# A decoder layer with routed experts: biases as one-row matmuls, turns read from PSUM, a one-input epsilon sum, later reloads

## The chip, the cores and the metric

One core of a Trainium2 chip runs the whole kernel. Times are device microseconds of one execution; several executions are timed, and one more is profiled. The engines are TensorE (PE), VectorE (DVE), ScalarE (ACT), GpSimd (POOL), and SyncE (SP), whose queue issues most of the transfers.

## The reference

Input `x` is [32, 64, 128] float32 and so is the context. Three blocks follow each other, each closed by a layer norm of the sum with its input:

```python
x = _layernorm(x + attn(x, ...))       # 16 heads of 8; softmax over the 32 steps of one batch entry
x = _layernorm(x + xattn(x, ctx, ...)) # 16 heads; softmax over the axis of heads (axis=1)
x = _layernorm(x + ffn(x, ...))

# xattn
qh = (q @ Wq + bq).reshape(n, H, t, D)
kh = (k @ Wk + bk).reshape(n, H, t, D)
vh = (v @ Wv + bv).reshape(n, H, t, D)
attn = softmax(einsum('nhtd,nhsd->nhts', qh, kh) / sqrt(128), axis=1)
# ffn
shared = gelu(x @ sW1 + sb1) @ sW2 + sb2
weights = softmax(x @ gW + gb); topv, topi = top_k(weights, 3)      # of 15 experts
out = shared + sum over the three chosen experts e of topv * (gelu(x @ rW1[e] + rb1[e]) @ rW2[e] + rb2[e]) + x
```

There are 2048 tokens of width 128; all arithmetic on them is float32. The biases `bq`, `bk`, `bv` are those that the change is about.

## The kernel before

The instructions of each engine stand in an order written out by hand at the end of each engine's block; engines meet only through semaphores. The 2048 tokens are 16 groups of 128 (`g`), four quarters of four groups (`c`).

**Self-attention.** For each group: `scores(g)` on PE into bank 2 or 3, `row_max` on VectorE, `subtract_max` on PE, `exps` on ScalarE, `row_sum` on VectorE, `normalise` on POOL, `turn` (a VectorE transpose of 32x32 blocks), `weighted` on PE, `u_out` on ScalarE, `out_proj` on PE, and for a quarter `ln1_added`, `ln1_stats`, `ln1_apply` on VectorE. Two groups are in flight at a time, since the banks and most buffers are double. Between these stand the projections of the context, `proj_ctx(i)`, i = 0 to 7, even i for K and odd for V. Each is four 128-column matmuls into one bank (bank 0 for i < 4, bank 5 after). VectorE then adds the bias out of PSUM into `ctx_row` (`ctx_out`, L1290 for K, L1295 for V) and turns that row (`ctx_turned`, L1308) into `kT` or `v_turned`; PE's next projection into the bank waits for the add. ScalarE spreads the result with masks into `k_heads2` and `v_pairs`.

**Cross-attention.** x1 is transposed on PE, projected by `proj_cq(o)`, o = 0 to 3, into bank 4; VectorE adds the bias (`q_out`, L1362) and turns (`q_turned`, L1374). Then 16 pairs p run through `scores2`, `head_max`, `subtract_max2`, `exps2`, `head_sum`, `normalise2` (POOL, 1.94 us each), `weighted2`, `u2_out`. For a quarter, `o_turned`, `orow_turned`, `out_proj2`, `ln2_stats` (its last instruction, L1428, adds epsilon to the variance of four groups), `rsqrt2` on POOL, `ln2_mean`, `x2_apply`.

**Routing.** `logits`, `route_top`, `ranks`, `route_slots`, `route_gates` for each quarter; then POOL scatters every token three times to its slot in the sorted rows `x_srt` (`scatter(first, count)`, L1858, 48 indirect DMAs). Scatter n needs the slots and gate weights of quarter n // 12. The shared expert runs on PE and ScalarE beside it (`shared_in`, `shared_gelu`, `gates_turned`, `shared_out`), and `shared_result(c)` on VectorE takes it out of PSUM.

**Tile loop.** NT = 62 tiles of 128 sorted rows. SP loads tile t once tile t - 7 is out of PSUM; PE transposes (L907), multiplies by the first weights (L916), ScalarE takes the gelu (L1241), PE multiplies by the second (L925), ScalarE writes `y_tile` (L1249), a ring of NB = 8 tiles, and POOL scatters each tile to its tokens' rows in DRAM, `y_tok` (L1920, 62 indirect DMAs). ScalarE writes a place of the ring only when its scatter has landed. By tile DONE_BY = 26, 38, 50 all rows of quarters 0, 1 and 2 are scattered; `reload_y` (L345, three transfers of 256 KB) brings a quarter's rows back, in SP's queue between tile loads, where it waits for those scatters (L446). VectorE adds them (`added`), `sum_stats` and `sum_mean` make the statistics, POOL takes the roots (L1915; those of quarters 2 and 3 after the last scatter), ScalarE and VectorE apply them, and `store` sends the output, four transfers of 64 KB a quarter.

```python
RELOAD_LAG = 9
...
for c in range(NC - 1):
    if t == min(DONE_BY[c] + RELOAD_LAG, NT - 1):
        for k in range(NB):
            sp.wait_ge(s_y_scattered[k], 16 * -(-(DONE_BY[c] - k) // NB))
        reload_y(sp, c)
```

The reloads of quarters 0, 1, 2 thus stand behind the loads of tiles 35, 47 and 59.

## Time and profile before

| | us |
|---|---|
| median of three runs | 314.92 |
| the three runs | 309.01, 314.92, 316.21 |
| the profiled execution | 310.14 |
| its span on the core | 308.3 |
| busy: PE / VectorE / ScalarE / POOL | 238.8 / 208.1 / 192.0 / 183.4 |

The profiled execution is 1.84 us longer than its span; starts in the rows count from the start of the span. Busy time of POOL leaves out the issue time between two of its indirect DMAs. TensorE multiplies float32 in two instructions for each matmul, and the end of a matmul record is modelled, so the time that one holds the queue is read from its start to the next start.

### The profile page before, as it was taken

To read this page: it belongs to the slowest core of one execution; us is meant where nothing else is said; L and a number is where in the kernel's file an instruction comes from. 1 tells how busy PE (TensorE), PEld (TensorE's weight loads), DVE (VectorE), ACT (ScalarE), POOL (GpSimd) and SP (SyncE) were. 2 spreads that over 40 slices of the span, in tenths; PEclk is the share of its full clock that TensorE was granted. 3 is DMA by queue.
4 is the path that set the end of the run, shared out by engine and by line. 5 is a ranking of instruction groups with operands and counts; after the bars stand their busy time and mean duration, and the time that the engine had idled before them with its cause. 6 is when DMAs were issued, how large, how long until landed. Compare 5 with 4: busy or idle time off the path is not lost.

```text
span 308.3 us, 7030 instructions
## 1 busy us (share of the span) xinstructions
PE 238.8 (77%) x2311; PEld 181.3 (59%) x2311; DVE 208.1 (67%) x572; ACT 192.0 (62%) x423; POOL 183.4 (59%) x169
## 2 busy tenths in 40 slices
PE   1997998867897886787669999589999949995400
PEld 0676867756543542344348747486899849995300
DVE  4478999999999999999755770122555404984650
ACT  2687997729985895768365460055987715774650
POOL 4253344540276736898787777524777865777840
PEclk9999999999998897999996579979999969999955
DMA  7964411105100000494011252132343352645431
GB/s 202 404 201 88 88 20 36 36 3 159 48 2 0 2 1 20 132 374 175 12 48 55 69 147 79 45 86 78 95 118 110 87 181 77 204 117 174 145 103 43
DMA packets 38196, 31.36 MB, mean 102 GB/s; under 512 B 12960, under 2 KB 31408, under 8 KB 37776
## 3 DMA queue, kind: packets, MB, share of 16 engines
q1 hardware_dynamic: 33312, 22.65, 25.6%
q0 software_dynamic: 3520, 7.27, 6.8%
q10 hardware_dynamic: 1328, 0.99, 1.2%
q8 instruction: 19, 0.31, 0.4%
q14 instruction: 17, 0.14, 0.2%
HBM read 19.42 MB, written 11.47 MB: 100 GB/s over the span
## 4 chain that ended last, share of the span: by engine, by line
DVE 30%; PE 19%; POOL 18%; issue 17%; DMA 6%; ACT 6%; SPq 1%; POOLq 0%; ACTq 0%; DVEq 0%
POOL x_srt L1858 8%; POOL y_tok L1920 8%; DVE prob_sums L1405 5%; DVE maxes L1399 4%; PE psum L916 4%; PE psum L925 4%; DVE prob_sums L1320 2%; DMA k_heads<-x_srt 2%; DMA bias_cols<-b_col 2%; ACT q_heads L964 2%; DVE maxes L1315 1%; DVE turned_room L1331 1%; PE psum L487 1%; PE psum L599 1%; DVE x_pre L1355 1%
## 5 line engine op out<-in xcount | busy, mean ns | idle before, releaser
L1920 POOL DMA_INDIRECT y_tok<-k_heads,y_rows x62 | 61.9, 999 | 32.3 <-ACT k_heads L1249 17.2
L1858 POOL DMA_INDIRECT x_srt<-v_blocks,slot x48 | 47.4, 986 | 15.4 <-issue 15.4
L1731 DVE COPY k_heads<-psum 128x128 f32<-128x128 f32 x62 | 17.8, 287 | 41.4 <-PE psum L907 41.2
L1835 POOL TENSOR_TENSOR k_heads<-k_heads,inv_sums 128x1024 f32<-128x1024 f32 x16 | 30.9, 1940 | 24.1 <-DVE inv_sums L1410 24.0
L1241 ACT ACTIVATE k_heads<-psum,k_heads 128x128 f32<-128x128 f32 x94 | 29.4, 363 | 23.3 <-PE psum L916 19.2
L916 PE MATMUL psum<-k_heads 128*128 128x128 f32 x188 | 29.7, 281 | 0.4 <-DVE k_heads L1731 0.4
L925 PE MATMUL psum<-k_heads 128*128 128x128 f32 x188 | 29.2, 278 | 0.3 <-ACT k_heads L1241 0.3
L1823 POOL TENSOR_TENSOR probs<-probs,inv_sums 128x512 f32<-128x512 f32 x16 | 16.7, 1048 | 21.2 <-DVE inv_sums L1325 21.1
L907 PE MATMUL psum<-consts,k_heads 128*128 128x128 f32 x62 | 17.8, 287 | 12.6 <-DMA k_heads<-x_srt 12.6
L916 PEld LDWEIGHTS psum<-k_heads 128*128 128x128 f32 x188 | 25.3, 195 | 1.2 <-DVE k_heads L1731 0.6
L925 PEld LDWEIGHTS psum<-k_heads 128*128 128x128 f32 x188 | 25.2, 195 | 0.5 <-ACT k_heads L1241 0.5
L1715 DVE COPY k_heads<-expert_w 128x514 f32 x47 | 21.1, 449 | 4.1 <-issue 3.4
L620 PE MATMUL psum<-k_heads,v_pairs 128*32 128x128 f32 x256 | 17.4, 401 | 7.9 <-POOL k_heads L1835 7.9
L1249 ACT ACTIVATE k_heads<-psum,k_heads 128x128 f32<-128x128 f32 x62 | 22.9, 369 | 1.0 <-PE psum L925 1.0
L599 PE MATMUL psum<-q_heads,k_heads 64*64 64x256 f32 x256 | 19.2, 419 | 3.4 <-ACT k_heads L1051 2.2
L1051 ACT ACTIVATE k_heads<-psum 128x1024 f32<-128x1024 f32 x16 | 16.3, 1028 | 7.9 <-PE psum L607 7.9
L1241 ACT ACTIVATE k_heads<-psum,expert_w 128x128 f32<-128x128 f32 x30 | 9.5, 372 | 17.0 <-PE psum L916 16.3
L1405 DVE TENSOR_REDUCE prob_sums<-k_heads 128x64 f32<-128x1024 f32 x16 | 19.1, 1196 | 0.5 <-ACT k_heads L1051 0.5
L1399 DVE TENSOR_REDUCE maxes<-psum 128x64 bf16<-128x1024 f32 x16 | 18.7, 1185 | 0.0
L507 PE MATMUL psum<-k_heads,q_heads 128*128 128x128 f32 x128 | 17.1, 280 | 1.7 <-ACT probs L982 1.1
L702 PE MATMUL psum<-ctxT_k,expert_w 128*128 128x512 f32 x32 | 17.2, 668 | 1.4 <-ACT turned_room L1105 0.8
L507 PEld LDWEIGHTS psum<-k_heads,q_heads 128*128 128x128 f32 x128 | 15.5, 191 | 4.1 <-issue 4.0
(176 smaller groups left out, 578.6 us busy)
## 6 DMA issues: line engine op xcount, KB each, us to landing
expert_w<-e_w SPq DMA_DIRECT2D x1, 4369.0 KB, 16.2
k_heads<-x_srt SPq DMA_DIRECT2D x62, 65.0 KB
q_heads<-y_tok SPq DMA_DIRECT2D x8, 256.0 KB, 3.6
x_srt<-pad SPq DMA_DIRECT2D x16, 65.0 KB
xT<-x_t SPq DMA_DIRECT2D x4, 256.0 KB, 6.6
x_rows<-x_n SPq DMA_DIRECT2D x1, 1024.0 KB, 10.1
ctxT_k<-ctx_k SPq DMA_DIRECT2D x1, 1024.0 KB, 12.0
ctxT_v<-ctx_v SPq DMA_DIRECT2D x1, 1024.0 KB, 13.7
```

The source lines that it names most:

```text
L507: mm = pe.matmul(bank[2 + g % 2][:, 128 * b:128 * b + 128], q_heads[:, c % 2, 4 * j + b, :], k_heads[:, c % 2, :, o:o + 32], start=(b == 0 ...
L599: mm = pe.matmul(bank[2 * (p % 2) + a][64 * n:64 * n + 64, 256 * r:256 * r + 256], k_heads2[64 * a:64 * a + 64, r, o, cols], q_heads2[64 * ...
L916: mm = pe.matmul(bank[2 + t % 2][:, P * a:P * a + P], tile_weights(t)[:, P * a:P * a + P], x_tileT[:, t % 2, :], start=True, stop=True)
L925: mm = pe.matmul(bank[6 + t % 2][:, 0:E], h_tile[:, t % 2, a, :], tile_weights(t)[:, FE + E * a:FE + E * a + E], start=(a == 0), stop=(a = ...
L1241: ins = act.activation(h_tile[:, t % 2, a, :], bank[2 + t % 2][:, P * a:P * a + P], ACT.Gelu, bias=tile_weights(t)[:, EW - 2 + a:EW - 1 + a])
L1249: act.activation(y_tile[:, t % NB, :], bank[6 + t % 2][:, 0:E], ACT.Copy, scale=x_tile[:, t % NB, E:E + 1]).then_inc(s_y_tile, 1)
L1399: dve.tensor_reduce(maxes2[:, p % 2, :], psum[:, 1024 * (p % 2):1024 * (p % 2) + 1024].rearrange("p (g t x) -> p t g x", g=4, x=4), mybir. ...
L1405: dve.tensor_reduce(prob_sums2[:, p % 2, :], probs2[:, p % 3, :].rearrange("p (t h) -> p t h", t=B), AX_X, ALU.add).then_inc(s_inv_sums2, 1)
L1715: dve.tensor_copy(stage[:, m % NS, :], expert_w[:, bass.ds(expert_of[m % 4], 1), :].rearrange("p a b -> p (a b)")).then_inc(s_staged, 1)
L1835: pool.tensor_tensor(probs2[:, p % 3, :].rearrange("p (t h) -> p t h", t=B), probs2[:, p % 3, :].rearrange("p (t h) -> p t h", t=B), inv_s ...
L1858: pool.indirect_dma_start(out=x_srt, out_offset=bass.IndirectOffsetOnAxis(ap=slot[:, n:n + 1], axis=0), in_=payloads[:, g, k, :], in_offse ...
L1920: pool.indirect_dma_start(out=y_tok, out_offset=bass.IndirectOffsetOnAxis(ap=y_rows[:, t:t + 1].bitcast(mybir.dt.uint32), axis=0), in_=y_t ...
```

## The change

- **Biases.** `row_bias` is new: one matmul with a stationary row of ones ([1, 128]) and the bias row repeated four times (512 columns), which starts the accumulation; the four projections then add to it. It stands ahead of each of the 8 `proj_ctx` and 4 `proj_cq`. `ctx_out`, `q_out` and the buffers `ctx_row`, `q_row` are gone. POOL sets the ones at the start.
- **Turns.** `ctx_turned` and `q_turned` read the bank itself, through the permuted view that the adds had; the bank is free for PE when the turn is done, not when the add is.
- **Epsilon.** `mean_var2` has a third column that holds epsilon, and the add is now a sum over two columns.
- **Reloads.** They stand behind the loads of tiles 42, 54 and 61.
- **Shared quarter 0.** `shared_result(0)` comes ahead of the instructions that count rows for each expert.
- **End.** The output is stored a group at a time as each is done; of the last four groups ScalarE applies one and VectorE three.
- **Orders.** The written-out orders of all engines change: many neighbours change places (among them `head_sum(8)` ahead of `route_top(0)`, `route_slots(1)` ahead of `ln2_stats(2)`, and shared work on PE ahead of `ranks(2)`). Around the start of cross-attention PE's order stays: `proj_ctx(5)`, `proj_cq(0)`, `proj_ctx(6)`, `proj_cq(1)`, `scores2(0)`, `scores2(1)`, `subtract_max2(0)`, `proj_cq(2)`, `subtract_max2(1)`.

```diff
-        RELOAD_LAG = 9
+        RELOAD_AT = (42, 54, NT - 1)
...
+            def row_bias(o, r):
+                pe.matmul(o, ones_row[:, :], bias_rows[0:1, r:r + E].unsqueeze(1).broadcast_to([1, 4, E]), start=True, stop=False)
...
-                    bank0_reader[0] = (s_ctx_row, i + 1)
+                    bank0_reader[0] = (s_ctx_turned, i + 1)
...
+                row_bias(bk, (R_XK, R_XV)[h])
                 for j in range(4):
-                    mm = pe.matmul(bk[:, E * j:E * j + E], src[:, o, j, :], weights[:, w:w + E], start=True, stop=True)
+                    mm = pe.matmul(bk[:, E * j:E * j + E], src[:, o, j, :], weights[:, w:w + E], start=False, stop=(j == 3))
...
+                row_bias(bank[4], R_XQ)
                 for j in range(4):
                     mm = pe.matmul(bank[4][:, E * j:E * j + E], x1T_room[:, 512 * o + P * j:512 * o + P * j + P],
-                                   weights[:, X_Q:X_Q + E], start=True, stop=True)
+                                   weights[:, X_Q:X_Q + E], start=False, stop=(j == 3))
...
-            def ctx_out(i):
-                o, h = i // 2, i % 2
-                if i == 0:
-                    dve.wait_ge(s_bias_rows, 16)
-                dve.wait_ge(s_ctx_proj, i + 1)
-                if i >= 2:
-                    dve.wait_ge(s_ctx_turned, i - 1)
-                bk = bank[0] if i < CTX_EARLY - 1 else bank[5]
-                if h == 0:
-                    dve.tensor_tensor(ctx_row[:, 0, :].rearrange("p (j h d) -> p j h d", j=16, h=4),
-                                      bk.rearrange("p (h j d) -> p j h d", h=4, j=16),
-                                      bias_rows[:, R_XK:R_XK + E].rearrange("p (j d) -> p j d", d=D).unsqueeze(2)
-                                      .broadcast_to([P, 16, 4, D]), ALU.add).then_inc(s_ctx_row, 1)
...
-                dve.transpose((kT, v_turned)[h][:, o % 2, :], ctx_row[:, h, :]).then_inc(s_ctx_turned, 1)
+                bk = bank[0] if i < CTX_EARLY - 1 else bank[5]
+                if h == 0:
+                    src = bk.rearrange("p (h j d) -> p j h d", h=4, j=16)
+                    dst = kT[:, o % 2, :].rearrange("p (j h d) -> p j h d", j=16, h=4)
+                else:
+                    src = bk.rearrange("p (k j d) -> p k d j", k=2, d=D)
+                    dst = v_turned[:, o % 2, :].rearrange("p (k d j) -> p k d j", k=2, d=D)
+                dve.transpose(dst, src).then_inc(s_ctx_turned, 1)
...
-            def q_out(o):
+            def q_turned(o):
                 dve.wait_ge(s_cq_proj, o + 1)
-                if o >= 1:
-                    dve.wait_ge(s_q_turned, o)
-                dve.tensor_tensor(q_row.rearrange("p (j h d) -> p j h d", j=16, h=4),
-                                  bank[4].rearrange("p (h j d) -> p j h d", h=4, j=16),
-                                  bias_rows[:, R_XQ:R_XQ + E].rearrange("p (j d) -> p j d", d=D).unsqueeze(2)
-                                  .broadcast_to([P, 16, 4, D]), ALU.add).then_inc(s_q_row, 1)
...
-                dve.transpose(qT[:, o % 2, :], q_row).then_inc(s_q_turned, 1)
+                dve.transpose(qT[:, o % 2, :].rearrange("p (j h d) -> p j h d", j=16, h=4),
+                              bank[4].rearrange("p (h j d) -> p j h d", h=4, j=16)).then_inc(s_q_turned, 1)
...
-                dve.tensor_scalar(rstd2[:, c % 2, :], mean_var2[:, c % 2, :, 1], EPS, None, ALU.add).then_inc(s_ln2, 1)
+                dve.tensor_reduce(rstd2[:, c % 2, :], mean_var2[:, c % 2, :, 1:3], AX_X, ALU.add).then_inc(s_ln2, 1)
...
+                dve.memset(mean_var2[:, :, :, 2], EPS).then_inc(s_router_ready, 1)
...
-                    if t == min(DONE_BY[c] + RELOAD_LAG, NT - 1):
+                    if t == RELOAD_AT[c]:
...
-        def store(queue, c, ps):
-            for j in ps:
-                dst = out[8 * j + 2 * c:8 * j + 2 * c + 2, :, :].rearrange("n (h b) e -> b (n h) e", h=2)
-                queue.dma_start(dst, acc[j::PAIRS, 4 * c:4 * c + 4, :]).then_inc(s_out, 16)
+        def store(queue, g):
+            dst = out.rearrange("(j q n) (h b) e -> q n h b j e", j=PAIRS, q=NC, h=2)[g // 4, g % 4 // 2, g % 2]
+            queue.dma_start(dst, acc[:, g, :]).then_inc(s_out, 16)
...
-            for g in range(NG - 2, NG):
-                ins = dve.tensor_scalar(acc[:, g, :], acc[:, g, :], rstd3[:, g:g + 1], nmean3[:, g:g + 1],
-                                        ALU.mult, ALU.add)
-            ins.then_inc(s_y_sum, 1)
+            for g in (NG - 2, NG - 3, NG - 1):
+                dve.tensor_scalar(acc[:, g, :], acc[:, g, :], rstd3[:, g:g + 1], nmean3[:, g:g + 1],
+                                  ALU.mult, ALU.add).then_inc(s_final_v, 1)
...
             count_bank = bank[CHAIN_BANK[3]]
+            shared_result(0)
             so_far = count_bank[:, 64:64 + RUNS].rearrange("p (c e) -> p c e", c=NC)
```

## Rows read from the trace of the kernel before

**Rows 1.** Windows, us: stretch, length, busy PE, PEld, DVE, ACT, POOL; granted clock, DMA
```profile
26.00:42.00 16.00, 15.05 (x236) 12.17 (x236) 14.21 (x27) 14.62 (x25) 6.29 (x6) 1.00 0.39 71
42.00:65.90 23.90, 21.23 (x444) 17.39 (x445) 22.90 (x66) 17.16 (x35) 11.33 (x14) 1.00 0.09 25
65.90:77.50 11.60, 8.19 (x72) 6.26 (x74) 11.46 (x42) 7.46 (x13) 2.07 (x3) 1.00 0.40 114
77.50:118.70 41.20, 32.76 (x374) 17.78 (x370) 39.88 (x75) 35.29 (x53) 23.32 (x14) 0.96 0.03 8
118.70:151.20 32.50, 25.83 (x276) 13.39 (x269) 30.87 (x73) 20.26 (x40) 27.58 (x21) 0.95 0.48 166
151.20:199.60 48.40, 41.76 (x221) 29.83 (x219) 21.95 (x91) 18.62 (x33) 36.40 (x37) 0.82 0.24 73
...
219.00:294.50 75.50, 61.10 (x503) 58.44 (x501) 43.64 (x151) 49.08 (x164) 56.31 (x56) 0.95 0.46 132
```

**Rows 2.** Timeline of POOL, scatters into the sorted rows: start, length, engine, line
```profile
151.25 1.06 POOL L1858 DMA_INDIRECT x_srt<-v_blocks,slot  x1 [0.83 <-issue]
...
167.57 0.96 POOL L1858 DMA_INDIRECT x_srt<-v_blocks,slot  x1 [0.30 <-issue]
...
197.27 0.96 POOL L1858 DMA_INDIRECT x_srt<-v_blocks,slot  x1 [0.30 <-issue]
```

**Rows 3.** Groups of instructions of VectorE: busy us, mean ns, idle before
```profile
L1308 DVE STREAM_TRANSPOSE expert_w<-expert_w 128x512 f32<-128x512 f32 x8 | 5.5, 688 | 0.1
...
L1390 DVE STREAM_TRANSPOSE v_rows<-turned_room 128x512 f32<-128x512 f32 x8 | 5.1, 680 | 0.3 <-ACT turned_room L1062 0.3
...
L1295 DVE TENSOR_TENSOR expert_w<-psum,bias_rows 128x512 f32<-128x512 f32 x4 | 4.3, 1072 | 0.0
...
L1290 DVE TENSOR_TENSOR expert_w<-psum,bias_rows 128x512 f32<-128x512 f32 x4 | 2.7, 673 | 0.2 <-PE psum L556 0.2
```

**Rows 4.** Timeline of TensorE: a 512-column projection, and a 16-row bias
```profile
38.35 1.02 PE L487 MATMUL psum<-xT,weights 128*128 128x512 f32 x2
39.21 0.39 PE L536 MATMUL psum<-weights,turned_room 128*128 128x128 f32 x2
...
184.96 0.48 PE L716 MATMUL psum<-expert_b,k_heads 16*128 16x128 f32 x2
185.38 1.16 PE L714 MATMUL psum<-expert_w,turned_room 128*128 128x128 f32 x8
```

**Rows 5.** Timeline of TensorE: from the projections to the first cross scores
```profile
70.73 1.06 PE L556 MATMUL psum<-weights,ctxT_v 128*128 128x128 f32 x8
71.62 1.06 PE L581 MATMUL psum<-weights,xT 128*128 128x128 f32 x8
...
75.49 1.09 PE L599 MATMUL psum<-q_heads,k_heads 64*64 64x256 f32 x16 [0.40 <-ACT q_heads L1043]
```

**Rows 6.** Timeline of VectorE around the epsilon add and the slots of quarter 2
```profile
147.39 1.90 DVE L1428 TENSOR_SCALAR rstd<-mean_var 128x4 f32<-128x4 f32 x1
...
149.83 0.20 DVE L1484 TENSOR_REDUCE logit_sum<-route_exp 128x4 f32<-128x60 f32 x1
...
164.92 0.34 DVE L1477 TENSOR_REDUCE slot<-probs 128x12 uint32<-128x180 f32 x1
```

**Rows 7.** Timeline of SP's queue: reload of quarter 0, tile loads, stores
```profile
243.81 0.84 SPq L345 DMA_DIRECT2D q_heads<-y_tok  x2
...
245.38 16.46 SPq L442 DMA_DIRECT2D k_heads<-x_srt  x12
...
292.49 9.35 SPq L361 DMA_DIRECT2D out<-x_rows  x14
```

**Rows 8.** Timeline of TensorE in the tile loop: first transpose after the reload
```profile
251.09 0.48 PE L907 MATMUL psum<-consts,k_heads 128*128 128x128 f32 x1 [5.00 <-DMA k_heads<-x_srt]
```

**Rows 9.** Timeline of POOL in the tile loop: the scatters that waited
```profile
253.96 0.96 POOL L1920 DMA_INDIRECT y_tok<-k_heads,y_rows  x1 [0.89 <-ACT k_heads L1249]
257.61 0.96 POOL L1920 DMA_INDIRECT y_tok<-k_heads,y_rows  x1 [2.70 <-ACT k_heads L1249]
```

362 lines of the change are left out of this document (175 added, 187 removed).

## The prediction

> **What bounds the kernel now.** I read the windows view first, cut where the program changes stage [rows 1]. It shows three regimes. From 26 to 151 us VectorE is the full engine: 14.21 of 16.0, 22.90 of 23.9, 11.46 of 11.6, 39.88 of 41.2 and 30.87 of 32.5 us. TensorE is not far behind in the first of these, 15.05 of 16.0 us, and in 77.5 to 118.7 it has 32.76 of 41.2. From 118.7 on POOL has 27.58 of 32.5, and from 151.2 to 199.6 it is the bound alone: its queue is one scatter after another, from 151.25 to 197.27 us, at a pace of (197.27 - 151.25) / 36 = 1.28 us, one of the 36 steps being a small power [rows 2]. In the tile loop, 219 to 294.5 us, it has 56.31 of 75.5 us booked, but each scatter is 0.96 us booked and 0.30 us of issue between two [rows 2], 1.26 us, and 54 of the 62 make 68 us of the 75.5. So a microsecond taken off VectorE counts in full only before the first scatter, near 119 us, and only if TensorE lets it pass; after that only what stops POOL counts.
>
> **The change part by part.** *VectorE, removed.* Eight bias adds of the context and four of the queries fall away: the adds of K and of the queries have one form, 8 x 0.673, and those of V another, 4 x 1.072: 9.67 us in all [rows 3]. Four lie between 20 and 38 us (3.5 us), the other eight between 68 and 95 us (6.2 us).
>
> *VectorE, altered.* Twelve block transposes now read PSUM through a permuted view. Before, the nearest ones read SBUF: 0.688 us plain, 0.680 with a permuted view on both sides [rows 3]. So the view with runs of eight costs nothing there. PSUM as the source is bounded by the adds: 0.673 us with runs of eight, 1.072 where the inner step is eight elements. I take 0.69 for the eight of K and Q, and for the four of V the middle, 0.88, with 0.69 and 1.07 as ends: 0.8 us more in all, 0 to 1.5. A gain over 0.69 is excluded, since no row of 512 columns on VectorE is shorter than about 0.63.
>
> *TensorE, added.* Twelve matmuls of one row by 128, 512 columns wide, float32, so two instructions each. A 512-column projection holds the queue from 38.35 to 39.21, 0.86 us [rows 4]. Its time is in columns and not in rows; the 16-row bias of the shared expert even costs extra: 184.96 to 185.38 is 0.42 us for 128 columns where the eight instructions before and after it take 0.22 a pair [rows 4]. So one lies between 0.86 and 1.06 us; I take 1.0, since here too the rows in use change before and after. Twelve are 12 us, 10.3 to 12.7. This is more than VectorE loses. The Trainium skill ("TensorE: Matmul & The Clock Gate", Why this matters for your kernels) says that a matmul of few rows takes as long as one of 128, which speaks against the change; by the rule alone, with no extra for the switch, the twelve would be 10.3 us in place of 12. The trace agrees that few rows are no cheaper, 0.42 against 0.22 us.
>
> *To 65.9 us.* Four of the twelve stand in 20 to 38 us. There TensorE has 0.95 us free in 16.0 [rows 1], so most of the 4 us lengthens its queue: the scores of the seventh group and after come 2 to 3 us later, while VectorE loses 3.5 us of work. From 42 us TensorE has 2.7 of 23.9 free and takes up the lateness, while VectorE, full before, waits for the scores and so gives back what it saved. I take 0 for the stage. Ends: a gain of 3.5 (all adds pass through), a loss of 3 (4.0 less the free 0.95).
>
> *65.9 to 118.7 us.* Four projections, two of context and two of queries, run in a row ahead of the first cross scores: 70.73 to 71.62 is the first, 0.89 us, and the scores start at 75.49 [rows 5]. With a bias each they need 4 x 1.89 = 7.6 us, to 78.3: 2.8 us later. VectorE meanwhile does the turns that it did after the first maxima (1.3 us) and is left 0.9 to 1.2 us late. Then the third query projection, 1.9 us, stands between two subtractions of the maximum and the next turn waits for it: about 1.3 us. Against both stand the two query adds and the last context add, 2.4 us. The sum is 0. Ends: a gain of 6.2, a loss of 4: eight biases, 8.0 us, less the 8.4 that TensorE has idle in the second part, of which at most half can be used, since it waits there for maxima and for POOL.
>
> *Epsilon as a sum.* The add took 1.90 us at 147.39 for four columns [rows 6]; POOL was in a multiply all that time. A sum over 60 columns into the same four takes 0.20 us two instructions on [rows 6], so a sum of two columns should be near 0.2. VectorE is no bound of POOL there but for one point: the routing weights of quarter 1, which stand behind it, gate the scatter at 151.25, with 0.83 us of idle instead of 0.2 [rows 2]. Gain 0.6 us, 0 to 1.7. The Trainium skill ("SBUF — State Buffer", Who interferes with whom) has it that such an add may take a port that it shares with GpSimd and is then held for the whole of a GpSimd instruction, and a reduction never is; the row of 1.90 us agrees.
>
> *Shared quarter 0 first.* One VectorE instruction of about 0.7 us goes ahead of the counts; under POOL's queue of scatters, costs nothing. The ranks of quarter 2 are now behind more shared work on TensorE: they were written at 164.92, and the scatter that needs them ran at 167.57 [rows 2, 6]. About 2.3 us of cover; past it each microsecond counts.
>
> *Reloads later.* The reload of quarter 0 was issued at 243.81, and the next load of a tile at 245.38 [rows 7]; it landed so late that TensorE stood 5.0 us to 251.09 [rows 8]. POOL lived on the scatters it had in hand, and lost only 0.89 and 2.70 us against a usual 0.30: 3.0 us [rows 9]. Seven tiles later the reload waits for no scatter, and TensorE is ahead of POOL by a full ring of eight tiles, some 10 us of cover, so even a stall of 5 us is hidden. VectorE's add at the same tile may wait a microsecond for the data, under the same cover. The third reload still needs the scatters of its tiles, but it now stands behind every load. Gain 3.0 us, 0 to 3.6.
>
> *The end.* SP issued 14 stores in 9.35 us without a gap to 301.84 [rows 7]. Now stores go group by group and start earlier, and three groups of the last four go to VectorE. Gain 0.5 us, 0 to 1.
>
> **The sum.** 0 + 0 + 0.6 + 3.0 + 0.5 = 4.1 us, so 310.14 - 4.1 = 306.0 for the profiled execution. The four executions before are 309.01, 310.14, 314.92 and 316.21; the median of the three timed ones is 1.5% above the profiled. I go by the mean of the four, 312.6, and forecast 308.5.
>
> **The rivals.** *VectorE's saving passes through.* For it: from 42 to 118.7 us it is 96 to 99% busy [rows 1]. Against it: TensorE's queue at 70.73 to 75.49 us and at 26 to 42. All of it: 9.67 - 0.8 + 4.1 = 13.0, 299.6 us; half of it, 304.
>
> *TensorE becomes the bound (slower).* Its place is 26 to 42 and 70 to 100 us, where each bias holds the queue 1.0 us ahead of scores or a subtraction of the maximum that VectorE waits for. All twelve on the path are 12 us, less 4.1: 312.6 + 7.9 = 320.5. It decides against the kernel once more than 4 of the 12 us stay, and over 2% once more than 10 do. Against it: 2.7 and 8.4 us free in two of the stretches. The ends of my stages, 3 + 4, give 315.5.
>
> *The reloads change nothing.* A reload of 768 KB still stops the tile loads behind it, and the scatters run dry at the new place. For it: TensorE's 5.0 us. Against it: the ring of eight tiles that POOL has in hand. 312.6 - 1.1 = 311.5.
>
> **How the numbers follow.** The forecast, near 308.5, has 0.45; VectorE's saving 0.25; TensorE's bound 0.15; reloads without effect 0.15. The range reaches from 301 to 316: half of the first rival and the ends of the second, the spread of the executions in it. 2% is 6.3 us, about what a measurement tells here. Faster by more takes most of the first rival and an upper part of the forecast, 0.27; slower by more the far part of TensorE's, 0.12; the rest, 0.61, is within.
>
> **What would show it.** Right: from the first of the four projections to the cross scores it is 7.6 us and not 4.8; VectorE has new idle time on TensorE's scores and on the query projection; the scatter that began near 119 us begins within 1.5 us of that; POOL has no idle over 1 us after its ninth tile scatter; the epsilon sum is near 0.2 us. Wrong: the first scatter comes 4 us or more earlier (VectorE's saving) or later (TensorE's bound); the V transposes take over 1.1 us; the one-row matmul holds the queue much less than 0.86 us; POOL waits for ACT after tile 42.

## The result and the profile after

The changed kernel takes 324.58 us, the median of ten runs from 319.89 to 326.43; the kernel before took 311.12 us beside it, ten runs from 308.57 to 316.21. The ratio is 1.043, with a 95% interval of 1.036 to 1.050: 13.5 us slower where 308.5 us had been forecast. Executions of one kernel differ by some per cent, and this ratio and the later ones compare the quicker executions of each kernel alone. The profiled execution took 326.02 us, with a span of 324.2 us against 308.3. It lies 1.4 us above the median of its kernel and the one before 1.0 us below its own, so the spans differ by 15.9 us, 2.4 more than the medians. The rest of this section looks for the 15.9.

The first view is again that of the windows: stretch, length, busy PE, PEld, DVE, ACT, POOL; granted clock, DMA.

```profile
26.00:42.00 16.00, 16.00 (x238) 12.28 (x236) 10.91 (x20) 12.99 (x21) 4.15 (x4) 1.00 0.45 86
42.00:65.90 23.90, 20.09 (x326) 15.46 (x330) 23.23 (x57) 18.06 (x35) 9.88 (x12) 0.94 0.08 24
65.90:77.50 11.60, 10.71 (x163) 7.16 (x160) 9.42 (x45) 5.50 (x14) 4.41 (x6) 0.94 0.16 47
77.50:118.70 41.20, 38.94 (x291) 21.13 (x294) 26.88 (x33) 25.03 (x34) 11.78 (x7) 0.80 0.10 27
```

Beside [rows 1] two columns have changed. TensorE has gone from 15.05 to 16.00 of 16.0 us in the first stretch and from 32.76 to 38.94 of 41.2 us in the last, and VectorE, which was full, from 39.88 to 26.88. And the granted clock of the last stretch is 0.80 where it was 0.96. The timeline of TensorE shows where both come from (start, length, engine, line, what):

```profile
70.52 1.12 PE L540 MATMUL psum<-bias_rows,ones_row 1*128 1x512 f32 x2
71.58 1.16 PE L562 MATMUL psum<-weights,ctxT_k 128*128 128x128 f32 x8
...
74.64 1.01 PE L572 MATMUL psum<-consts,x_pre 128*128 128x128 f32 x4 [0.61 <-DVE x_pre L1351]
75.58 1.12 PE L540 MATMUL psum<-bias_rows,ones_row 1*128 1x512 f32 x2
76.63 1.90 PE L562 MATMUL psum<-weights,ctxT_v 128*128 128x128 f32 x8
78.46 2.07 PE L540 MATMUL psum<-bias_rows,ones_row 1*128 1x512 f32 x2
80.46 2.08 PE L588 MATMUL psum<-weights,xT 128*128 128x128 f32 x8
...
88.47 2.08 PE L588 MATMUL psum<-weights,xT 128*128 128x128 f32 x8
90.48 1.99 PE L606 MATMUL psum<-q_heads,k_heads 64*64 64x256 f32 x16
```

The row of ones at 70.52 holds the queue for 1.06 us and the one at 75.58 for 1.05. The next, at 78.46, holds it for 2.00, and so does each of the projections between. That is not more work but half the speed. The windows view says it in one row: from 78 to 90 us TensorE is busy for all of the 12.00 us, and the clock that it was granted is 0.50, the lower level, 1.2 in place of 2.4 GHz.

```profile
78.00:90.00 12.00, 12.00 (x32) 6.82 (x32) 3.72 (x7) 5.38 (x9) 0.00 (x0) 0.50 0.33 89
```

The whole stretch at the lower level is 17.0 us long:

```profile
76.90:93.90 17.00, 17.00 (x70) 9.96 (x69) 5.66 (x9) 6.48 (x10) 0.00 (x0) 0.50 0.24 66
```

VectorE is busy for 3.72 us of the twelve from 78 to 90 us and POOL for none. VectorE's timeline shows what each turn waited for: the projection ahead of it.

```profile
82.57 0.72 DVE L1361 STREAM_TRANSPOSE v_blocks<-psum 128x512 f32<-128x512 f32 x1 [3.23 <-PE psum L588]
83.33 1.56 DVE L1367 TENSOR_SCALAR q_heads<-v_blocks,consts 128x128 f32<-128x128 f32 x4
86.58 0.72 DVE L1304 STREAM_TRANSPOSE expert_w<-psum 128x512 f32<-128x512 f32 x1 [1.69 <-PE psum L562]
90.59 0.72 DVE L1361 STREAM_TRANSPOSE v_blocks<-psum 128x512 f32<-128x512 f32 x1 [3.29 <-PE psum L588]
```

To divide the 15.9 us I use nine marks that every trace has: the last `ln1_added` on VectorE, the first `scores2` on TensorE, the first, thirteenth and last of POOL's 48 scatters of the sorted rows, its first, ninth and last tile scatter, and the end of the span. The first column is a time, the others are the microseconds from mark to mark.

| profile | last ln1 sum | to scores2 | to scatter 1 | to 13 | to 48 | to tile 1 | to 9 | to 62 | to the end |
|---|---|---|---|---|---|---|---|---|---|
| before | 65.88 | 9.61 | 44.15 | 31.61 | 46.02 | 8.07 | 13.72 | 73.96 | 15.3 |
| after | 70.63 | 19.85 | 45.16 | 32.59 | 46.11 | 8.16 | 14.66 | 71.74 | 15.3 |
| difference | +4.75 | +10.24 | +1.01 | +0.98 | +0.09 | +0.09 | +0.94 | -2.22 | 0.0 |

So 15 of the 15.9 us are lost before the first cross scores. From the ninth to the last tile scatter 2.2 us come back, but 0.9 us more are spent from the first to the ninth, so the tile scatters as a whole give back 1.3 us. The end gives nothing. The groups of VectorE (busy us, mean ns, idle before) show that the work itself did become cheaper, as it was meant to:

```profile
L1304 DVE STREAM_TRANSPOSE expert_w<-psum 128x512 f32<-128x512 f32 x8 | 5.7, 716 | 11.4 <-PE psum L562 8.8 <-issue 2.5
L1361 DVE STREAM_TRANSPOSE v_blocks<-psum 128x512 f32<-128x512 f32 x4 | 2.8, 701 | 7.9 <-PE psum L588 7.9
...
L1416 DVE TENSOR_REDUCE rstd<-mean_var 128x4 f32<-128x8 f32 x4 | 0.6, 161 | 0.1
```

Twelve turns out of PSUM take 8.5 us where turns and adds took some 18, and ahead of them stand 19.3 us of idle time, nearly all of it new, of which 16.7 end with a projection of TensorE.

### The profile page after: what moved, and what is told of

It is laid out like the page before. It is cut to its first block, busy times and chain, and to the rows that moved or that the text cites. A ratio compares the mean times of both kernels' runs of the same rounds, so it can differ in the third digit from the quotient of the medians.

```text
span 324.2 us, 7057 instructions
## 1 busy us (share of the span) xinstructions
PE 253.7 (78%) x2335; PEld 185.4 (57%) x2335; DVE 204.4 (63%) x562; ACT 193.2 (60%) x422; POOL 184.7 (57%) x170
## 4 chain that ended last, share of the span: by engine, by line
PE 42%; DVE 20%; POOL 16%; issue 11%; DMA 5%; ACT 3%; SPq 0%; POOLq 0%; DVEq 0%; ACTq 0%
POOL x_srt L1836 10%; PE psum L923 6%; PE psum L932 5%; PE psum L540 4%; DVE prob_sums L1393 4%; PE psum L507 4%; POOL y_tok L1900 3%; PE psum L562 3%; DVE maxes L1387 3%; PE psum L524 3%; PE psum L606 2%; PE psum L588 2%; PE psum L914 2%; DMA bias_cols<-b_col 2%; DMA k_heads<-x_srt 2%
## 5 line engine op out<-in xcount | busy, mean ns | idle before, releaser
L1900 POOL DMA_INDIRECT y_tok<-k_heads,y_rows x62 | 62.9, 1014 | 30.1 <-ACT k_heads L1256 14.8
L914 PE MATMUL psum<-consts,k_heads 128*128 128x128 f32 x62 | 17.7, 286 | 13.5 <-DMA k_heads<-x_srt 13.5
L709 PE MATMUL psum<-ctxT_k,expert_w 128*128 128x512 f32 x32 | 16.7, 646 | 1.5 <-ACT turned_room L1112 1.4
## 6 DMA issues: line engine op xcount, KB each, us to landing
ctxT_v<-ctx_v SPq DMA_DIRECT2D x1, 1024.0 KB, 13.5
```

Source lines behind the costliest of these rows:

```text
L914: pe.transpose(bank[t % 2][:, 0:P], x_tile[:, t % NB, 0:E], ident).then_inc(s_tile_turned, 1)
L1900: pool.indirect_dma_start(out=y_tok, out_offset=bass.IndirectOffsetOnAxis(ap=y_rows[:, t:t + 1].bitcast(mybir.dt.uint32), axis=0), in_=y_t ...
```

## The experiments

The main theory (A) was that matmuls which fill one row of the array let TensorE's clock fall. Against it stood that the twelve matmuls cost their plain length on a full queue (B), and that the new orders of the engines are at fault, with or without biases (C). The kernels ran in four groups. The kernel before, run again beside each, had medians of 312.74, 311.34, 313.41 and 312.38 us, with executions from 307.04 to 319.15 us.

**All 128 rows.** Ones divided by 128 on 128 partitions, against the bias that stands on all of them anyway. The sum is the same, the number of columns too.

```diff
-        ones_row = sb("ones_row", [1, P])
+        ones_row = sb("ones_row", [P, P])
-            pool.memset(ones_row[:, :], 1.0)
+            pool.memset(ones_row[:, :], 1.0 / P)
-                pe.matmul(o, ones_row[:, :], bias_rows[0:1, r:r + E].unsqueeze(1).broadcast_to([1, 4, E]), ...)
+                pe.matmul(o, ones_row[:, :], bias_rows[:, r:r + E].unsqueeze(1).broadcast_to([P, 4, E]), ...)
```

> The changed kernel with the ones as a full stationary of 128 x 128 (each 1/128) and the bias row on all 128 partitions: same columns, same instructions, same orders, same result; only the rows in use go from 1 to 128. Theory A (matmuls of one row do not hold TensorE's clock): the granted clock stays at 2.4 GHz where it fell to 1.2 (76.6 to 94 us), the four projections before the cross scores take 4 x 1.8 us and not 12 us, and the time falls by 5 to 8 us, to about 318. Theory B (the clock fell for the idle time before it, 72 to 76 us, or for the orders): the clock falls at the same place, and the time stays within 1 us, 324. In both the switch of rows, 0.19 us for each bias, goes: 1.05 to 0.86 us each.

314.9 us (313.52 to 315.82), ratio to before 1.013 (1.008 to 1.017): 9.7 us of the loss are gone. TensorE's timeline in this kernel:

```profile
74.42 1.02 PE L540 MATMUL psum<-bias_rows,ones_row 128*128 128x512 f32 x2
75.28 1.05 PE L562 MATMUL psum<-weights,ctxT_v 128*128 128x128 f32 x8
76.18 1.02 PE L540 MATMUL psum<-bias_rows,ones_row 128*128 128x512 f32 x2
...
80.54 1.05 PE L588 MATMUL psum<-weights,xT 128*128 128x128 f32 x8
81.52 1.74 PE L606 MATMUL psum<-q_heads,k_heads 64*64 64x256 f32 x28
```

Two things differ. The clock is at its upper level from 66.0 us to past the first cross scores; its one fall ahead of them, from 62.6 to 66.0 us, the changed kernel has too, from 63.2 to 66.6. And a bias holds the queue for 0.86 us, from 74.42 to 75.28, not 1.05, and the projection behind it for 0.90, not 1.09. The change of rows before and after the bias costs 0.2 us each time.

**No biases.** The same kernel without the twelve matmuls. It leaves the biases of q, k and v out of the computation, so other experts are chosen and the tiles differ; it is read up to the last scatter alone.

```diff
-                row_bias(bk, (R_XK, R_XV)[h])
...
-                row_bias(bank[4], R_XQ)
```

> The changed kernel without the twelve bias matmuls; the biases bq, bk and bv of cross-attention are left out of the computation, all else is as in the changed kernel. Theory A and B both: TensorE loses 12 us of queue. If the matmuls are the whole cost (A, and the plain column count), it is faster than the kernel before by what VectorE saved and the reloads gave: about 300 to 304. If the new orders are at fault (theory C), it stays above 311.

Its time, 297.25 us, isn't comparable. Its marks are: the last ln1 sum at 66.43, then 10.29, 41.97, 32.56 and 46.08 us, and the last scatter at 197.33, where the kernel before had it at 197.27. This was the surprise of the first group. Even with TensorE's added work taken away altogether, and 9.7 us less on VectorE, the new kernel reaches its tiles no earlier. Something besides the biases costs what VectorE saves. (Its clock was at the lower level from 71.1 to 74.5 us, with no bias matmul in the kernel.)

**bf16, one row.** Ones and biases in bf16, so one instruction in place of two and a quarter of the time. The biases are rounded to bf16.

```diff
-        ones_row = sb("ones_row", [1, P])
+        ones_row = sb("ones_row", [1, P], BF16)
+        bias_bf = bias_rows[0:1, 5 * E:6 * E].bitcast(BF16)
+        bias_bf_q = bias_rows[0:1, R_XV:R_XV + E].bitcast(BF16)
-                pe.matmul(o, ones_row[:, :], bias_rows[0:1, r:r + E]...
+                pe.matmul(o, ones_row[:, :], {R_XV: bias_bf[:, 0:E], R_XK: bias_bf[:, E:2 * E], R_XQ: bias_bf_q[:, 0:E]}[r]...
```

> The changed kernel with ones and bias row in bfloat16 (the biases rounded): one instruction of 512 columns instead of two, still one row. If the price is columns: 0.43 instead of 0.86 us each, about 5 us back in all, to 319, more where the clock then stays up. If theory A holds, the stretch of one-row work is half as long and the clock may fall later or not at all, 314 to 319; if B holds, the clock falls at the same time and 3 to 5 us come back.

311.86 us (310.1 to 315.78), ratio 0.997 (0.992 to 1.001). The cross scores start 12.69 us after the ln1 sum. The clock was at its lower level from 71.4 to 78.2 us, 6.8 us where the changed kernel has 17.0, and back up ahead of the cross scores at 81.37.

**The rest alone.** The kernel before, orders and bias adds included, with the later reloads, the sum of epsilon and the stores by group; shared quarter 0 stays where it was.

```diff
-                    if t == min(DONE_BY[c] + RELOAD_LAG, NT - 1):
+                    if t == RELOAD_AT[c]:
-                dve.tensor_scalar(rstd2[:, c % 2, :], mean_var2[:, c % 2, :, 1], EPS, None, ALU.add).then_inc(s_ln2, 1)
+                dve.tensor_reduce(rstd2[:, c % 2, :], mean_var2[:, c % 2, :, 1:3], AX_X, ALU.add).then_inc(s_ln2, 1)
-                store(act, NC - 1, range(PAIRS // 2, PAIRS))
+                store(act, NG - 4)
```

> The kernel before, in its own orders and with its own bias adds, with the other parts of the change alone: later reloads, epsilon as a sum, stores by group (shared quarter 0 stays where it was). By the prediction's terms it gains 3.0 + 0.5 + up to 0.6 = 3.5 to 4.1 us against the kernel before: 307 to 308. If the later reloads stop the tile loop at their new place it stays within 1 us of 311.

309.2 us (306.85 to 312.15), ratio 0.984 (0.973 to 0.994). So the parts that don't touch the biases are worth 3.5 us, and the biases with the orders cost all of the loss and more.

**Where the one-row form hurts.** 128 rows in the first four context projections, one row in the eight later ones.

```diff
+        ones_sq = expert_w[:, 4, 0:P]
+            def full_bias(o, r):
+                pe.matmul(o, ones_sq, bias_rows[:, r:r + E].unsqueeze(1).broadcast_to([P, 4, E]), start=True, stop=False)
-                row_bias(bk, (R_XK, R_XV)[h])
+                (full_bias if i < 4 else row_bias)(bk, (R_XK, R_XV)[h])
```

> Where does the one-row bias cost its time? This is the new kernel with 128-row biases (ones/128 on 128 partitions) in the first four context projections, and the one-row form kept in the eight late projections behind the output projections. If the slow clock arises only in the run of projections at 75 to 90 us, the last ln1 sum comes at 66 to 70 us, the cross scores still start 8 to 10 us later than with 128 rows everywhere (at 88 to 91 us), and the time is 321 to 324 us. If the early four bring the clock down and it stays down from there, the time is 315 to 317 us, as with 128 rows everywhere.

323.74 us (322.77 to 325.64). The step to the cross scores is 18.17 us, 6.2 more than with 128 rows everywhere; the last ln1 sum comes at 69.12, and with 128 rows everywhere it came at 69.57. The early four give little back, and the loss to the clock stands in the run of projections behind self-attention, as the first answer has it.

**bf16 on 128 rows.**

```diff
-        ones_row = sb("ones_row", [1, P])
+        ones_row = sb("ones_row", [P, P], BF16)
-            pool.memset(ones_row[:, :], 1.0)
+            pool.memset(ones_row[:, :], 1.0 / P)
+            pool.tensor_copy(bias_q[:, :], bias_rows[:, R_XQ:R_XQ + E])
```

> Biases in bf16 on all 128 partitions (ones/128 in bf16, biases rounded to bf16): one pass of a matrix that fills the array. Theory A (a matmul that fills few rows doesn't hold the clock, and a 4-byte one costs four passes besides) expects 0.22 us for each and no dip at 74 to 78 us as the one-row bf16 form had it: cross scores at 77 to 79 us, the first scatter at 120 to 122 us, 309 to 311 us. If what matters is only the number of passes, it equals the one-row bf16 kernel, 311 to 313 us with cross scores at 81 us.

309.85 us (308.11 to 311.15), ratio 0.998 (0.994 to 1.002). To the cross scores it is 9.38 us, 3.3 less than with bf16 on one row and the shortest of any; the first scatter comes at 119.19. The time, the cross scores at 77.40 and the first scatter, a little under its 120 to 122, are those of theory A.

**The old orders.** Every engine's order as in the kernel before, biases in bf16 on 128 rows, blocks turned out of PSUM, and the rest.

```diff
-            ctx_out(4)
+            ctx_turned(4)
...
-            ctx_turned(4)
-            ctx_out(5)
-            q_out(0)
-            q_turned(0)
             ctx_turned(5)
+            q_turned(0)
```

> The orders of the kernel before on every engine, the biases as bf16 matmuls on 128 rows, K, V and Q blocks turned straight out of PSUM, with the later reloads, the sum of epsilon and the stores by group. If the new orders are what spoils the VectorE saving, this is 304 to 307 us, the first scatter 3 to 5 us earlier than the 119.6 us of the kernel before. If the saving is nothing because other engines set the pace, it is 307 to 311 us, as the kernel with the rest alone, with the first scatter at 118 to 121 us.

306.87 us (305.58 to 308.03), ratio 0.986 (0.978 to 0.994). It is 3.0 us faster than the same biases in the new orders. The time lies in the range of the first answer, and the first scatter, at 117.38, between the two, 2.3 us earlier than before: about a quarter of the 9.67 us that VectorE was spared passes through. It is a rough share, since the kernels with the bias adds in the old orders had it anywhere from 119.18 to 123.36 us in five profiles.

**The reloads back.** The rest alone, with the reloads at tiles 35, 47 and 59.

```diff
-        RELOAD_AT = (42, 54, NT - 1)
+        RELOAD_AT = (35, 47, 59)
```

> The kernel with the rest alone (orders and bias additions of before, sum of epsilon, stores by group), with its reloads back at tiles 35, 47 and 59. If the later reloads are the gain of the rest, as predicted with 3.0 us, it is 311 to 313 us, and POOL waits 0.9 and 2.7 us after the ninth tile's scatter again. If the gain is from the end and the epsilon sums, it is 308 to 310 us.

314.77 us (313.53 to 315.79), 5.6 us more than the rest with late reloads. The spans of the two profiles differ by 4.6 us, and the marks say where. From the ninth to the last tile scatter it is 72.33 against 71.19 us, a difference of 1.1, and from the first to the ninth 14.63 against 13.73, 0.9. The rest lies earlier, in instructions that are the same in both: the first scatter comes at 123.36 against 120.70, 2.7 us later. Of these, 1.1 us are the start of the first matmul, at 7.15 against 6.00 us, and 0.7 us the way from the last ln1 sum to the cross scores. For that way the windows rows from 66 to 78 us show a cause. First that of the kernel with late reloads, with a granted clock of 0.86:

```profile
66.00:78.00 12.00, 9.28 (x66) 7.57 (x66) 10.77 (x41) 6.67 (x12) 2.42 (x4) 0.86 0.39 111
```

And that of this one, with 0.72 over the same code:

```profile
66.00:78.00 12.00, 9.88 (x79) 8.63 (x78) 9.95 (x45) 5.27 (x11) 2.52 (x4) 0.72 0.28 81
```

**The rest once more, and the reloads alone.** The second kernel is the one before with `RELOAD_AT` and nothing else.

> The kernel with the rest alone (later reloads, sum of epsilon, stores by group) once more, beside the kernel before with later reloads alone. Two profiles with the same instructions up to the tile loop had their first scatter at 120.7 and 123.4 us, with a granted clock of 0.86 and 0.72 in the twelve microseconds from 66 us. If that is chance from run to run, the median here is 308 to 312 us and no more than 3 us from the first; if the 5.6 us between the two medians was the reload times, it is 307 to 310 us again.

> The kernel before with one edit: the reloads at tiles 42, 54 and 61 instead of 35, 47 and 59. The prediction's step says 3.0 us less (308 to 309 us), with no wait of POOL over 0.8 us at 250 to 262 us. What the trace of the kernel with all parts but this one bears out is about 1.1 us less between the ninth tile's scatter and the last (73.0 against 74.0 us). If the waits were hidden by VectorE's lead over POOL, nothing: 310.5 to 312 us.

309.14 us (308.37 to 310.97) and 309.84 us (306.95 to 310.18), beside a kernel before at 313.41. The kernel before ran from 307.04 to 319.15 us here, and its two quickest executions, 307.04 and 308.93, are no slower than the reloads alone, so these totals show no gain; the marks do. The rest repeats its first median of 309.2, so the 314.77 belongs to its neighbour alone. The reloads alone bring the stretch from the ninth to the last tile scatter from 73.96 to 71.73 us, 2.2 us, and none of POOL's waits from 250 to 262 us is over 0.31. From the first tile scatter on it is 1.3 us (14.60 + 71.73 against 13.72 + 73.96), and 2.0 us between the two kernels with the rest (13.73 + 71.19 against 14.63 + 72.33). So the later reloads are worth 1.3 to 2.2 us, by where one starts to count, and not the 3.0 us of the prediction.

The kernel with the reloads alone has no bias matmul, and yet its clock falls too:

```profile
71.10:74.50 3.40, 3.34 (x16) 3.21 (x17) 2.60 (x17) 2.81 (x8) 0.00 (x0) 0.50 0.52 153
```

Five profiles have the same instructions up to the cross scores, but for one small memset on VectorE that three of them add. In two of them (the kernel before, and the rest once more) the clock is up all the way from the last ln1 sum, and the step takes 9.6 and 9.7 us. In two it is down for 3.4 us, and the step takes 10.5 and 10.7. With the old reloads it is down for 6.8 us, and the step takes 11.2. A fall of the clock is thus nothing that needs a one-row matmul, and by itself it costs about 1 us here. What is special to the changed kernel is that the clock stays down for 17.0 us.

**32 rows.**

```diff
-        ones_row = sb("ones_row", [1, P])
+        ones_row = sb("ones_row", [32, P])
-            pool.memset(ones_row[:, :], 1.0)
+            pool.memset(ones_row[:, :], 1.0 / 32)
-                pe.matmul(o, ones_row[:, :], bias_rows[0:1, r:r + E]...
+                pe.matmul(o, ones_row[:, :], bias_rows[0:32, r:r + E]...
```

> The new kernel with its bias matmuls on 32 partitions (ones/32) instead of one. If the clock follows how much of the array the matmul fills, 32 rows lie between: cross scores at 84 to 89 us, 317 to 322 us. If one row is a special case (all four row groups but a quarter idle behaves as full), it is as 128 rows: cross scores at 81 to 83 us, 314 to 316 us. If four groups are needed, as one row: 90 us, 323 to 326 us.

Three of four executions took 323.3 to 325.34 us at a mean clock near 0.90, and one took 316.99 us with 0.921. In the profile the step to the cross scores is 20.59 us, and from 78 to 90 us the clock is 0.50 as with one row: in three of four executions 32 rows are no better than one. The quick one shows that the time without the long fall is possible with 32 rows too.

**One row in the old orders.** As the kernel with the old orders above, with the changed kernel's 4-byte, one-row biases.

> The orders of the kernel before with the biases as in the new kernel, 4-byte matmuls of one row, blocks turned straight out of PSUM, and the rest. If the one-row form is the cause whatever the order, the four projections behind the fourth block of the context run at the lower clock (two microseconds for each bias), the cross scores start at 86 to 91 us and the time is 319 to 324 us. If the new order shares the blame, it is 312 to 316 us with cross scores at 80 to 83 us.

319.61 us (318.66 to 322.03). The cross scores start at 87.06. The windows row from 78 to 90 us of this kernel is that of the changed one: all of it busy, half the clock.

```profile
78.00:90.00 12.00, 12.00 (x54) 6.97 (x56) 4.14 (x8) 5.20 (x8) 0.00 (x0) 0.50 0.25 70
```

So with one-row biases the clock stays down in either order, here from 76.8 to 90.4 us.

**64 rows.** The same edit with 64 for 32.

> The new kernel with its bias matmuls on 64 partitions (ones/64). If what holds the clock up is that a matmul fills more than half of the array, this is as one row: cross scores at 87 to 91 us, 321 to 326 us. If half is enough, as 128 rows: cross scores at 81 to 83 us, 313 to 316 us.

317.43, 317.65 and 317.85 us with a clock of 0.920 to 0.927, and once 325.44 us with 0.882. The profile, one of the quick ones, has the clock up from 67.3 us on, and yet is slower than 128 rows. From 72 to 77 us TensorE is busy for 4.19 of 5.0 us in this profile and in that of the changed kernel alike; the idle time is the same, and the clock falls there in the one with one row alone. The two times, near 317.6 and near 325 us, are also the two times of the kernel with 32 rows; one slow execution of four here and three of four there are too few to tell 32 rows from 64. Its timeline has the extra of changing rows by itself, at full clock:

```profile
77.88 1.12 PE L540 MATMUL psum<-bias_rows,ones_row 64*128 64x512 f32 x2
78.93 1.16 PE L588 MATMUL psum<-weights,xT 128*128 128x128 f32 x8
80.02 1.12 PE L540 MATMUL psum<-bias_rows,ones_row 64*128 64x512 f32 x2
```

A pair of bias and projection takes 80.02 - 77.88 = 2.14 us, where it is 1.76 us with 128 rows. The two expectations had only the clock in them and not this extra, so neither holds as written: the cross scores at 84.30 lie between, and so does the median of 317.75 us.

**128 rows, 4 bytes, in the old orders; and the best version again.** The first is the kernel with one row in the old orders, with the edit of the first experiment; the second is the kernel with bf16 biases in the old orders, as it was.

> The orders of the kernel before, 4-byte biases on 128 rows, turns straight out of PSUM, and the rest. With one row this was 319.6 us, with bf16 on 128 rows 306.9. If the one-row form is the whole difference, it stays near the bf16 version, with 12 x 0.65 us more of TensorE of which up to the four in a row (2.6 us) and the early four (2.6 us) are seen: cross scores at 77 to 80 us, 308 to 312 us. If the four passes of a 4-byte bias matter more than the rows, it is 315 to 319 us.

> The version with the old orders and bf16 biases on 128 rows once more, in five rounds. If its gain is real, 305.5 to 308 us, 1 to 2% below the kernel before run beside it; if it was the kernel before's spread, 308 to 312 us.

312.25 us (309.86 to 315.1), ratio 1.002 (0.997 to 1.007), just over the upper end of the first answer, with the cross scores at 80.16. And 306.09 us (302.92 to 309.5), ratio to the kernel before 0.978 (0.970 to 0.987). This version, with the kernel before's orders, bf16 biases on 128 rows, turns out of PSUM and the rest, is faster than both kernels. Its price is that three biases are rounded to bf16.

The marks of all of them side by side (the rest alone and bf16 in the old orders have two profiles each, of one kernel):

| profile | biases | orders | last ln1 sum | to scores2 | to scatter 1 | to 13 | 9 to 62 |
|---|---|---|---|---|---|---|---|
| before | VectorE | old | 65.88 | 9.61 | 44.15 | 31.61 | 73.96 |
| after | one row | new | 70.63 | 19.85 | 45.16 | 32.59 | 71.74 |
| 32 rows | 32 rows | new | 70.05 | 20.59 | 44.95 | 32.56 | 71.84 |
| 64 rows | 64 rows | new | 70.79 | 13.51 | 44.01 | 32.56 | 71.57 |
| 128 rows | 128 rows | new | 69.57 | 11.95 | 42.98 | 32.57 | 71.09 |
| bf16, one row | bf16 | new | 68.68 | 12.69 | 43.48 | 32.58 | 71.41 |
| 128 rows early, one row late | 128 and 1 row | new | 69.12 | 18.17 | 45.30 | 32.57 | 71.40 |
| bf16, 128 rows | bf16 | new | 68.02 | 9.38 | 41.79 | 32.58 | 71.04 |
| no biases | none | new | 66.43 | 10.29 | 41.97 | 32.56 | - |
| one row, old orders | one row | old | 68.79 | 18.27 | 44.63 | 30.75 | 71.50 |
| 128 rows, old orders | 128 rows | old | 68.20 | 11.96 | 43.82 | 30.76 | 71.17 |
| bf16, old orders | bf16 | old | 65.53 | 9.38 | 42.47 | 30.87 | 71.02 |
| bf16, old orders, again | bf16 | old | 66.04 | 9.38 | 42.29 | 30.74 | 71.49 |
| the rest alone | VectorE | old | 66.40 | 10.52 | 43.78 | 30.73 | 71.19 |
| the rest alone, again | VectorE | old | 65.88 | 9.70 | 43.61 | 30.73 | 71.37 |
| the rest, old reloads | VectorE | old | 67.84 | 11.23 | 44.29 | 30.74 | 72.33 |
| reloads alone | VectorE | old | 67.15 | 10.71 | 43.45 | 31.61 | 71.73 |

The column to the cross scores hardly depends on the orders: 19.85 and 18.27, 11.95 and 11.96, 9.38 and 9.38. It depends on the form of the bias and on how long the clock is down, and by amounts that can be added up. From bf16 to 4 bytes it is 4 x (0.86 - 0.22) = 2.6 us. From 128 to 64 rows it is 4 x (2.14 - 1.76) = 1.5 us. From there to one row, where all else is equal, it is 6.3 us, the clock; in the old orders, where it is down for 13.6 and not 17.0 us, one row comes to 4.8 us more than the 64 rows of the new.

## Why the prediction was wrong, point by point

**The step that failed** is the term "With a bias each they need 4 x 1.89 = 7.6 us, to 78.3: 2.8 us later". From the bias at 75.58 to the cross scores at 90.48 it was 14.9 us. Two errors are in it. The smaller: the prediction saw that a change of rows costs extra, and put it on the bias alone, 1.0 us. The projection behind pays as well, so a pair is 2.14 us at full clock and not 1.89, in all 8.6 us. The larger is 6.3 us and was no term of any sum: the clock, which stayed at its lower level from 76.9 to 93.9 us. The prediction priced each instruction at the speed of its row in the trace of before, where TensorE was at 1.00 in this stretch [rows 1]. It never asked whether the added instructions would keep it there. With 128 rows in place of one, the same instructions in the same order and nothing else changed, the clock stays up and the run takes 4 x 1.76 us. It is not a matter of busy time, since TensorE was busy for 12.00 of 12.00 us at 0.50. The Trainium skill ("TensorE: Matmul & The Clock Gate", What's actually happening) has it that the clock is set by how busy TensorE has been; the trace, with its 12.00 us at 0.50, does not agree as long as every instruction counts as busy, on however few rows.

**The twelve biases, 1.0 us each.** At full clock they hold the queue for 1.05 us, so the size was right within its ends of 0.86 and 1.06. With the projection's share they cost 1.25, and those at 78.46, 82.47 and 86.47 stand where the clock is at its lower level, 2.0 us each.

**To 65.9 us, 0.** It was a loss of 4.75 us, beyond the end of 3. The prediction called VectorE the full engine here, but its own row has TensorE at 15.05 of 16.0 us and VectorE at 14.21 [rows 1]. The runs divide the loss. In the old orders the one-row biases bring the last ln1 sum from 65.53 to 68.79, 3.3 us over those of bf16. The new orders bring it from 65.53 to 68.02 with bf16 biases, 2.5 us. The two together would put it at 71.3, and it came at 70.63; the first matmul itself starts anywhere from 5.7 to 7.2 us in these profiles, so a microsecond of such a difference is chance. Counted from that matmul, the new orders cost 2.6 us with bf16, 2.2 with 128 rows and 1.8 with one row, and the one-row form 2.9 us in the old orders and 2.1 in the new over bf16. "VectorE ... gives back what it saved" came true and went on: TensorE is full, 16.00 of 16.0, and VectorE's saving turned to idle time. The change of orders had been read for a few moved neighbours only and was given no price.

**65.9 to 118.7 us, 0.** It was a loss of 11.3 us, 10.2 of them ahead of the cross scores; the first scatter came 16.0 us later, at 135.64, where 4 us had been named as the sign of TensorE's bound. Behind them "against both stand ..." was right in kind: with bf16 biases in the old orders, where TensorE has little to add, the stretch to the first scatter is 42.47 against 44.15 us, 1.7 us less. That is all that passes through of the 6.2 us that VectorE is spared there.

**The turns.** The eight of the context take 0.72 us in the mean, also the four of V, given 0.88, and the four of the queries 0.70. The source in PSUM costs at most 0.03 us over SBUF [rows 3], and the view with an inner step of eight costs nothing in a turn, though it does in an add.

**Epsilon as a sum.** The row is 0.16 us, "near 0.2". The gain of 0.6 us was really there: in all kernels with the old orders and this sum the stretch from the first to the thirteenth scatter is 30.73 to 30.88 us, against 31.61, 0.9 us less. POOL's wait ahead of that scatter, 0.83 us [rows 2], is 0.20. In the changed kernel it is covered by a wait of the new orders. POOL stood 1.90 us ahead of its multiply of pair 15, for a reciprocal of VectorE; its timeline shows it, and that of the kernel with bf16 biases in the old orders has no such wait (the wait stands in brackets):

```profile
163.84 1.93 POOL L1813 TENSOR_TENSOR k_heads<-k_heads,inv_sums 128x1024 f32<-128x1024 f32 x1 [1.90 <-DVE inv_sums L1398]
```

All kernels with the new orders have 32.56 to 32.59 us here, all with the old ones and the sum 30.73 to 30.88: the new orders cost 1.8 us in this stretch whatever the biases.

**Shared quarter 0, nothing.** Right: from the thirteenth scatter to the last it is 46.11 against 46.02 us, and POOL doesn't wait for ranks.

**Reloads, 3.0 us.** The mechanism was right and the size too large. POOL has no wait over 0.5 us after its ninth tile scatter, where 0.89 and 2.70 us had stood [rows 9], and from there to the last it is 2.2 us shorter, in the kernel with this edit alone too. Over all 62 scatters it is 1.3 us in both. The 0.9 us that the first nine take more are not tied to the reloads, since the kernel with the old reload times and the rest has them too (14.63 us) and the rest with late reloads has not (13.73). The term took the whole of both waits beyond 0.30 us. The kernel with the old reload times and the rest had only one such wait, of 1.32 us, and lost 1.1: the price isn't a fixed one.

**The end, 0.5 us.** Nothing: 15.3 us from the last tile scatter to the end of the span in both, and in the kernel with the reloads alone, which has the old end. Stores that start earlier don't end earlier, since the last group's sum, statistics and store are the chain there and they stayed.

**The rivals.** "TensorE becomes the bound" named the place, 26 to 42 and 70 to 100 us, and the sign, and gave 320.5 us. The time was 324.6, outside the range of 301 to 316, and even this rival had no term for the clock. It had been given 0.15, for the free time of TensorE in two stretches; but free time averaged over 41 us says little of the run of four projections, in which 4.76 - 4 x 0.89 = 1.2 us were free. "All twelve on the path" is not what happened either: without the long fall of the clock, as in the quick executions with 64 rows, it is 317.4 to 317.9 us, and the 7 us above that are the clock. "VectorE's saving passes through" and "the reloads change nothing" fell.

**What stays open.** Why the stage from the last scatter to the first tile takes 8.1 us in some kernels and 9.9 to 10.8 in most with the rest in old orders (once 8.18 in a kernel that had 10.40 before), and which of the moved instructions costs the 2.5 us before 66 us, wasn't tried apart. Nor was the 0.9 us between the first and the ninth tile scatter. The kernel with the rest and the old reloads was at 313.53 to 315.79 us in all four executions, over the kernel before's median of 311.34 beside it, and these 3.4 us are explained only in part. What the chip counts when it lowers the clock isn't shown: the runs vary the rows filled, and find the clock of that stretch in the profiles at the lower level with 1 and 32 and at the upper one with 64 and 128. The times of the other executions say that 32 and 64 rows can each have either. Why is not shown.

## What to carry to other kernels

Before work is moved to TensorE, price it as a pair with its neighbour and ask what it does to the clock, not only how long its row is. A bias by matmul belongs on all 128 partitions, with ones divided by 128: same columns, same result, no change of rows. That only takes the loss away: in float32 it was still no faster than the kernel before (ratio 1.002 in the old orders). In a kernel with written-out orders, test the new orders and the new operations apart: here each hid what the other did, and the gain that was kept, 1 to 2%, came from the old orders with the new operations. Much of it is the rest: alone it has medians of 309.2 and 309.1 us, and bf16 biases bring them to 306.9 and 306.1. Their own share of 2 to 3 us is a difference between groups of runs; the profiles bear it out with 51.9 and 51.7 us from the last ln1 sum to the first scatter against 54.3 and 53.3. And where two versions differ by more than their steps allow, compare marks and clock over the code that is the same in both before believing the totals.

## What the runs showed of the hardware

- A queue of one-row, 4-byte matmuls and full projections in turn, TensorE busy throughout, ran at a granted clock of 0.50 from 78 to 90 us: 2.00 us for a 512-column bias in place of 1.05. With 32 rows it was the same in the profile and by the time in three executions of four; with 64 rows the mean clock of the whole execution was 0.920 to 0.927 in three of four and 0.882 in one; with 128 it was up in the profiles of both orders.
- The clock also fell in kernels without any bias matmul, for 3.4 us (71.1 to 74.5 us with the reloads alone) or 6.8 us (71.2 to 78.0 with the rest and the old reloads). With one-row or 32-row float32 biases in that run of projections it stayed down for 13.6 to 17.1 us (four profiles).
- Going from a matmul on 128 rows to one on 64 or fewer and back adds about 0.2 us each time: 1.05 and 1.09 us with 1 or 64 rows, 0.86 and 0.90 us with 128.
- A block transpose of 128x512 float32 by VectorE took 0.70 to 0.72 us in the mean out of PSUM, with an inner step of eight or without, and 0.68 to 0.70 out of SBUF.
- The same instructions, up to the tile loop, met the lower clock to different extents in two kernels, 0.86 and 0.72 from 66 to 78 us, and their first scatters were 2.7 us apart, 0.7 of it between the last ln1 sum and the cross scores.
